# Unpacking layer 0's FP4 weights and the first mixing in one stage, with the mixing's products on VectorE

## The diff under test

One stage now holds both unpackings and the mixing, after the factors. VectorE's program interleaves them: a turn has one pair of experts' gate and up weights, one tile of the mixing, one pair's down weights and another tile, eight times; the seventeenth expert comes at the end. The three products of a tile are made by VectorE, and GpSimd only issues the loads of f. Words, scales and unpacked output have one buffer for each of the two weights. All loads and stores of weights are issued by SyncE, with the next pair's loads ahead of a pair's stores, and the scales of a pair come in one DMA in place of eight or six. Several mixing tiles are written in place of others (fm, um, logs and exact are gone).

```diff
+class Unpack:
+    def __init__(self, s, name, experts, words_dram, scales_dram, out_dram, mags, signs, mag_mask, sign_mask):
+        self.s, self.words_dram, self.scales_dram, self.out_dram = s, words_dram, scales_dram, out_dram
+        self.mags, self.signs, self.mag_mask, self.sign_mask = mags, signs, mag_mask, sign_mask
+        self.G, self.N = scales_dram.shape[0] // experts, words_dram.shape[1]
+        self.W = 16 * self.G
+        self.words, self.scales = s.sb(f"{name}_words", [P, self.N], INT32), s.sb(f"{name}_scales", [P, self.N])
+        self.out = s.sb(f"{name}_out", [P, 8, self.N])
+        self.loaded, self.stored, self.step, self.unpacked = (
+            s.sem(f"{name}_{n}") for n in ("loaded", "stored", "step", "unpacked"))
+    def load(self, sp, n, count=2):
+        rows, groups = count * self.W, count * self.G
+        sp.dma_start(self.words[0:rows, :], self.words_dram[bass.ds(n * 2 * self.W, rows), :]).then_inc(self.loaded, 16)
+        sp.dma_start(self.scales[0:rows, :],
+                     self.scales_dram[bass.ds(n * 2 * self.G, groups), :].unsqueeze(1).broadcast_to([groups, 16, self.N]))\
+          .then_inc(self.loaded, 16)
+    def unpack(self, dve, n, count=2):
+        rows, N, mag, sign = count * self.W, self.N, self.mags, self.signs
+        w = self.words[0:rows, :]
+        masked = lambda m: m[0:rows, :].broadcast_to([rows, N])
+        part = lambda m: m[0:rows, 0:N]
+        dve.wait_ge(self.loaded, 32 * n + 32)
+        dve.scalar_tensor_tensor(part(mag[0]), w, 2, masked(self.mag_mask), ALU.logical_shift_left, ALU.bitwise_and)
+        dve.scalar_tensor_tensor(part(sign[0]), w, 4, masked(self.sign_mask), ALU.logical_shift_left, ALU.bitwise_and)
+        dve.scalar_tensor_tensor(part(mag[1]), w, 2, masked(self.mag_mask), ALU.logical_shift_right, ALU.bitwise_and)
+        dve.tensor_tensor(part(sign[1]), w, masked(self.sign_mask), ALU.bitwise_and).then_inc(self.step, 1)
+        dve.wait_ge(self.step, 2 * n + 1)
+        for odd in range(2):
+            last = dve.tensor_tensor(part(mag[odd]), part(mag[odd]), part(sign[odd]), ALU.bitwise_or)
+        last.then_inc(self.step, 1)
+        self.s.apart(dve, self.step, 2 * n + 2)
+        if not isinstance(n, int) or n > 0:
+            self.s.apart(dve, self.stored, 16 * 2 * self.G * n)
+        for odd in range(2):
+            codes = part(mag[odd]).bitcast(FP8).rearrange("p (n b) -> p b n", b=4)
+            last = dve.scalar_tensor_tensor(self.out[0:rows, odd::2, :], codes, 64.0,
+                                            self.scales[0:rows, :].unsqueeze(1).broadcast_to([rows, 4, N]), ALU.mult, ALU.mult)
+        last.then_inc(self.unpacked, 1)
+    def store(self, sp, n, count=2):
+        for e in range(count):
+            dst = self.out_dram[bass.ds(2 * n + e, 1), :, :].rearrange("e (a r) (k n) -> k r (e a) n", r=16, k=self.G)
+            for k in range(self.G):
+                rows = slice(16 * (self.G * e + k), 16 * (self.G * e + k + 1))
+                sp.dma_start(dst[k], self.out[rows, :, :]).then_inc(self.stored, 16)
...
+def open_stage(nc, name, xT, x_in, hT, ident, f_dram, decay_of, bonus_of, factor_of, experts, packed):
+    PAIRS = experts // 2
     LAST = TILES // 2 - 1
     with Stage(nc, name) as s:
-        f, fm, um, ek, ekv, euk, euv, nf, nb, df, db, den, logs, tmp, rec, exact = (
-            s.sb(n, [P, 2, SEQ]) for n in ("f", "fm", "um", "ek", "ekv", "euk", "euv", "nf", "nb", "df", "db",
-                                           "den", "logs", "tmp", "rec", "exact"))
+        f, ek, ekv, euk, euv, nf, nb, df, db, den, tmp, rec = (
+            s.sb(n, [P, 2, SEQ]) for n in ("f", "ek", "ekv", "euk", "euv", "nf", "nb", "df", "db",
+                                           "den", "tmp", "rec"))
         ps_num, ps_den = ([s.ps(f"{n}{j}", [P, SEQ]) for j in range(2)] for n in ("ps_num", "ps_den"))
         f_in = [s.sem(f"f_in{j}") for j in range(2)]
         clipped, exps, products, sigmoids, scans = (s.sem(n) for n in ("clipped", "exps", "products", "sigmoids", "scans"))
         den_sums, num_sums, floored, inverted = (s.sem(n) for n in ("den_sums", "num_sums", "floored", "inverted"))
         tmp_done, h_done, refined = s.sem("tmp_done"), s.sem("h_done"), s.sem("refined")
+        mags, signs = ([s.sb(f"{n}{odd}", [P, 768], INT32) for odd in range(2)] for n in ("mag", "sign"))
+        mag_mask, sign_mask = s.sb("mag_mask", [P, 1], INT32), s.sb("sign_mask", [P, 1], INT32)
+        masks = s.sem("masks")
+        gate_up, down = (Unpack(s, n, experts, *part, mags, signs, mag_mask, sign_mask)
+                         for n, part in zip(("gate_up", "down"), packed))
         @block.sync
         def _(sp):
-            for j in range(2):
-                sp.dma_start(f[:, j, :], f_dram[:, j * SEQ:(j + 1) * SEQ]).then_inc(f_in[j], 16)
-            with sp.Fori(1, TILES // 2) as i:
-                for j in range(2):
-                    n = 2 * i + j
-                    sp.wait_ge(products, 2 * n - 2)
-                    sp.dma_start(f[:, j, :], f_dram[:, bass.ds(n * SEQ, SEQ)]).then_inc(f_in[j], 16)
+            gate_up.load(sp, 0)
+            down.load(sp, 0)
+            def turn(i, count):
+                for unit in (gate_up, down):
+                    sp.wait_ge(unit.unpacked, i + 1)
+                    unit.load(sp, i + 1, count)
+                    unit.store(sp, i)
+            turn(0, 2)
+            with sp.Fori(1, PAIRS - 1) as i:
+                turn(i, 2)
+            turn(PAIRS - 1, 1)
+            for unit in (gate_up, down):
+                sp.wait_ge(unit.unpacked, PAIRS + 1)
+                unit.store(sp, PAIRS, 1)
+            for unit in (gate_up, down):
+                sp.wait_ge(unit.stored, 16 * unit.G * experts)
         @block.scalar
         def _(act):
             def exponents(i, j):
                 n = 2 * i + j
                 act.wait_ge(clipped, 2 * n + 1)
-                after(act, products, 2 * n - 2)
-                act.activation(ek[:, j, :], fm[:, j, :], ACT.Exp).then_inc(exps, 1)
+                act.activation(ek[:, j, :], ek[:, j, :], ACT.Exp).then_inc(exps, 1)
                 act.wait_ge(clipped, 2 * n + 2)
-                after(act, den_sums, n - 1)
-                act.activation(euk[:, j, :], um[:, j, :], ACT.Exp).then_inc(exps, 1)
             def invert(i, j):
                 n = 2 * i + j
                 act.wait_ge(floored, n + 1)
                 after(act, tmp_done, n - 1)
-                act.activation(logs[:, j, :], den[:, j, :], ACT.Ln).then_inc(inverted, 1)
+                act.activation(rec[:, j, :], den[:, j, :], ACT.Ln).then_inc(inverted, 1)
                 act.wait_ge(inverted, 2 * n + 1)
-                act.activation(rec[:, j, :], logs[:, j, :], ACT.Exp, scale=-1.0).then_inc(inverted, 1)
+                act.activation(rec[:, j, :], rec[:, j, :], ACT.Exp, scale=-1.0).then_inc(inverted, 1)
...
         @block.gpsimd
         def _(pool):
-            def make_h(i, j):
+            def load_f(i, j):
                 n = 2 * i + j
-                pool.wait_ge(tmp_done, n + 1)
-                tile = bass.ds(n * SEQ, SEQ)
-                pool.tensor_tensor(hT[:, tile], hT[:, tile], tmp[:, j, :], ALU.mult).then_inc(h_done, 1)
-            def make_products(i, j):
-                n = 2 * i + j
-                pool.wait_ge(exps, 2 * n + 1)
-                after(pool, scans, 4 * n - 4)
-                pool.tensor_tensor(ekv[:, j, :], ek[:, j, :], f[:, j, :], ALU.mult).then_inc(products, 1)
-                pool.wait_ge(exps, 2 * n + 2)
-                after(pool, num_sums, n - 1)
-                pool.tensor_tensor(euv[:, j, :], euk[:, j, :], f[:, j, :], ALU.mult).then_inc(products, 1)
-            pool.wait_ge(sigmoids, TILES)
-            make_products(0, 0)
-            make_products(0, 1)
-            make_h(0, 0)
+                after(pool, products, 2 * n - 2)
+                pool.dma_start(f[:, j, :], f_dram[:, bass.ds(n * SEQ, SEQ)]).then_inc(f_in[j], 16)
+            load_f(0, 0)
+            load_f(0, 1)
             with pool.Fori(1, LAST + 1) as i:
-                make_products(i, 0)
-                make_h(i - 1, 1)
-                make_products(i, 1)
-                make_h(i, 0)
-            make_h(LAST, 1)
+                load_f(i, 0)
+                load_f(i, 1)
...
             def clip(i, j):
                 n = 2 * i + j
                 dve.wait_ge(f_in[j], 16 * i + 16)
-                after(dve, exps, 2 * n - 2)
-                dve.tensor_scalar(fm[:, j, :], f[:, j, :], 30.0, None, ALU.min).then_inc(clipped, 1)
-                dve.tensor_scalar(um[:, j, :], f[:, j, :], bonus_of[:, bass.ds(n, 1)], 30.0, ALU.add, ALU.min)\
+                after(dve, den_sums, n - 1)
+                dve.tensor_scalar(ek[:, j, :], f[:, j, :], 30.0, None, ALU.min).then_inc(clipped, 1)
+                dve.tensor_scalar(euk[:, j, :], f[:, j, :], bonus_of[:, bass.ds(n, 1)], 30.0, ALU.add, ALU.min)\
```

(79 more changed lines are left out.)

## The program it belongs to

```python
x: (4, 512, 512) f32 = batch, time, channel;  side f of the same shape;  cond (4, 128)
for each of four layers:
    h = sigmoid(x) * mixing(f)        # elementwise, per channel a scan over time, forward and backward
    x = x + FFN_layer(h)              # sparse experts (layers 0, 1, 3), float8 layer (2)

mixing (tf = sigmoid(sum of cond), per batch; decay = exp(-exp(w)) * (0.5 + 0.5 * tf)):
    ek = exp(min(f, 30)); ekv = ek * f; euk = exp(min(u + f, 30))
    nf, df = forward scans of ekv, ek:   a = a * decay + ekv_t ;  b = b * decay + ek_t
    nb, db = the same, backward
    num = nf + nb - ekv + euk * f
    den = df + db - ek + euk
    out = sigmoid(x) * num / max(den, 1e-8) * (0.8 + 0.2 * tf)

layer 0's weights (17 experts, 16 and a shared one), packed 8 codes of 4 bits to an int32:
    codes = packed >> (0, 4, .., 28) & 15
    w = FP4_LUT[codes] * scales       # one scale for 128 input rows
```

## The kernel as it stood

| what | us |
|---|---|
| median of the timed runs | 3448.34 |
| the profiled execution's own time; its span | 3448.05; 3446.5 |
| unpacking gate and up: first to last DVE instruction | 18.4 to 165.2 |
| unpacking down: the same | 187.5 to 273.4 |
| factors: first load issued, last load in, last DVE instruction | 281.0, 283.5, 286.6 |
| first mixing: sigmoids; first scan; last product | 288.6 to 297.0; 299.0; 470.9 to 472.1 |
| routing of layer 0: first instruction | 472.9 |
| DMA share of 60 to 80, of 200 to 220, of 340 to 360 us | 0.98, 0.88, 0.09 |
| DVE busy in the same three stretches of 20 us | 13.45, 16.35, 19.12 |
| stored by one pair of experts: gate and up; down | 8 x 384 KB; 6 x 256 KB |

### Its profile

The page is one execution under the profiler, slowest core; times in us unless marked ns, Lnnn a source line. Parts: engine busy times, 40 slices in busy tenths (PEclk is TensorE's granted clock), DMA queues, the critical chain, the costliest instruction groups (busy, mean ns, idle before and its releaser), DMA issues. The chain is left out here.

```text
span 3446.5 us, 46077 instructions
## 1 busy us (share of the span) xinstructions
PE 2182.8 (63%) x8935; PEld 1130.9 (33%) x8936; DVE 2084.6 (60%) x3308; ACT 1231.0 (36%) x2532; POOL 1607.5 (47%) x1810
## 2 busy tenths in 40 slices
PE   0004661299999999941411068888567767559996
PEld 0001231155555555520201034444233333323332
DVE  5667962188888888855675446556367777711111
ACT  0003210154444444410011057777666666411111
POOL 0003524565655665656057446666634544223332
PEclk9999875599999999975655589999788888779998
DMA  7972045557567665446733266656453222059996
GB/s 210 210 169 66 24 200 215 218 153 198 145 203 211 174 209 143 120 132 188 311 103 115 78 210 208 184 172 200 130 171 107 79 53 69 14 139 262 261 258 169
DMA packets 230746, 558.59 MB, mean 162 GB/s; under 512 B 75773, under 2 KB 100990, under 8 KB 223108
## 3 DMA queue, kind: packets, MB, share of 16 engines
q1 hardware_dynamic: 144868, 317.70, 29.3%
q0 software_dynamic: 61744, 187.20, 19.8%
q10 hardware_dynamic: 24048, 52.70, 6.4%
HBM read 636.95 MB, written 289.52 MB: 269 GB/s over the span
## 5 line engine op out<-in xcount | busy, mean ns | idle before, releaser
L1630 PE MATMUL tiles_ps_g<-tiles_wgu,tiles_xgT 128*128 (+1 forms) x2056 | 617.9, 437 | 29.3 <-issue 12.8
L1649 PE MATMUL tiles_ps_y<-tiles_wd,tiles_midT 128*128 (+2 forms) x1222 | 512.6, 537 | 0.5
L1630 PEld LDWEIGHTS tiles_ps_g<-tiles_wgu,tiles_xgT 128*128 128x128 f32 (+2 forms) x2056 | 282.3, 144 | 226.4 <-issue 105.6
L2049 POOL TENSOR_TENSOR all_hT<-all_hT 128x512 f32<-128x512 f32 x192 | 326.1, 1708 | 55.8 <-DVE all_hT L1974 48.3
L1598 POOL DMA_DIRECT2D l_y_rows<-tiles_y x289 | 162.3, 561 | 297.5 <-DVE tiles_y L1752 277.0
L833 POOL DMA_INDIRECT l_x_rows<-send_rows,send_picked x208 | 212.1, 1019 | 139.2 <-DVE send_picked L801 76.1
L1630 PE MATMUL tiles_ps_u<-tiles_wgu,tiles_xgT 128*128 x776 | 266.1, 486 | 0.0
L1015 POOL DMA_INDIRECT l_x_rows<-chain_rows,chain_picks x128 | 133.1, 1040 | 273.5 <-DVE chain_run L1377 239.4
L1693 ACT ACTIVATE tiles_sil<-tiles_ps_g 128x384 f32<-128x384 f32 (+1 forms) x161 | 68.4, 425 | 490.4 <-PE tiles_ps_u L1630 314.3
L1649 PEld LDWEIGHTS tiles_ps_y<-tiles_wd,tiles_midT 128*128 128x128 f32 (+2 forms) x1222 | 170.2, 150 | 161.9 <-issue 136.2
L1583 POOL DMA_INDIRECT out_rows<-tiles_y,tiles_ids x64 | 91.2, 1425 | 261.4 <-DMA out_rows<-tiles_y,tiles_ids 236.6
(11 more groups left out here) (327 smaller groups left out, 4828.1 us busy)
## 6 DMA issues: line engine op xcount, KB each, us to landing
tiles_wgu<-l_gate_up SPq DMA_DIRECT2D x97, 1536.0 KB
tiles_wd<-l_down SPq DMA_DIRECT2D x97, 768.0 KB
tiles_wgu<-l_gate_up_bf SPq DMA_DIRECT2D x192, 384.0 KB
l_x_rows<-route_zeros SPq DMA_DIRECT2D x24, 2048.0 KB, 29.6
tiles_wgu<-in_l_gate_up SPq DMA_DIRECT2D x64, 768.0 KB
tiles_wd<-l_down_bf SPq DMA_DIRECT2D x192, 192.0 KB
l_gate_up<-unpack_gate_up_out ACTq DMA_DIRECT2D x68, 384.0 KB
tiles_xg<-l_x_rows SPq DMA_DIRECT2D x97, 256.0 KB, 2.9
```

Source lines behind the costliest of these rows:

```text
L1630: last = pe.matmul(ps[b][:, 0:hi - lo], xgT[t.j][:, kt, :], home(wgu, at, kt)[:, lo:hi], start=kt == 0, stop=kt == CT - 1)
L1649: last = pe.matmul(ps_y[t.j % 2][:, :], midT[t.j][:, c, :], home(wd, at, c), start=c == 0, stop=c == IC - 1)
L2049: add = lambda a, b: pool.tensor_tensor(a, a, b, ALU.add).then_inc(self.sums, 1)
```

## On the chip

The kernel now needs 2.6% less time.

The changed kernel takes 3361.39 us (median; 3358.82 to 3363.12) beside 3449.06 us for the kernel before in the same comparison: ratio 0.9743, 95% interval 0.9727 to 0.976, so some 88 us or 2.6% faster. The forecast was 3369 us.

What follows compares the result with a forecast made beforehand. VectorE was to bound the joint stage: start at 32 us, 349 us of work, 5 of small waits and 6 at the end put routing near 392 us, 81 us earlier. Predicted 3369 us, range 3350 to 3398.

Steps and rivals of the forecast that it cites:

- What the unpacking waited for: Gate and up unpacking before the change: claimed bound by its stores, DMA share 0.98, VectorE busy 13.45 of 20 us.
- VectorE bounds the joint stage: Joint stage: VectorE should bound all of it, with 27 us of transfers beneath a 41 us turn; single buffers should do.
- The strongest case against: Joint stage: unpacking waits for whole transfers, turn 68 us, stage 578 us, kernel about 3600 us; chance of slower 0.03.
- VectorE's sum: Joint stage: 184.4 us for nine pairs of each weight plus 165 us for 16 mixing tiles, together 349 us.
- 5 us of small waits: Joint stage: allowance added to VectorE's 349 us of work before the routing starts.
- The products cost VectorE less than GpSimd did: Mixing tiles: three products add 2.0 us a tile, while losing the slowing beside GpSimd saves 2.4 us.
- The start and the end of the stage: Joint stage: VectorE starts at 32 us, factors' loads landing about 18; last store and barrier take 6 us.
- The forecast's own sum: Whole kernel: routing starts near 392 us, 81 us earlier, later stages untouched; stated time 3369 us.

## Looking back

### Why the prediction was right, and which step missed

**The main cause.** The unpacking waits for its transfers and the mixing does not, and one VectorE program now fills the waits of the first with the second. With all unpacking put ahead of the mixing in the same joint stage (and two small waits a pair added, of which the one between two pairs made 3.5 us in all), VectorE waited 54.1 us for stores, and the kernel took 3417.03 us in place of 3361.39. In the changed kernel it waited for no weights' transfer at all. That is 51.5 of the 86.8 us by which the routing of layer 0 begins earlier.

**What the unpacking waited for (partly wrong).** The forecast said that the gate and up unpacking was bound by its stores. In the kernel before VectorE's waits inside the two unpackings ended with loads of scales, 34.7 us for gate and up and 9.1 us for down, and only 1.7 us with a store, while the DMA share was 0.93 (40 to 160 us, gate and up). So the limit was the transfers together. With a pair's loads issued ahead of its stores, and the weights unpacked one pair behind the other, the waits ended with stores. The forecast's sum does not hang on it.

**The account of the 86.8 us**, by the routing's start in one trace of each of four kernels: before 472.96; with the products on VectorE and nothing else changed 463.38; with one joint stage in sequence 437.59; interleaved 386.12. So 9.6 us come from the products, 25.8 from the single stage, 51.5 from the interleaving.

**VectorE bounds the joint stage (right).** The forecast put the transfers of 27 us beneath a turn of 41 us. The turn took 41.4 us, with VectorE busy 335.9 of 349.8 us and a DMA share of 0.62. The strongest case against, that single buffers and one queue make each unpacking wait for its whole transfer (about 3600 us), did not come: the next conversion of a weight is a whole turn away, so one buffer has most of 41 us to empty. Even with nothing between the pairs it did not: a pair of both weights then took 27.6 us at a DMA share of 0.90, near the 27 us of the separate stages, and not VectorE's 20.5 us and the transfers one after the other.

**VectorE's sum (right, but for its small waits).** 184.4 us for nine pairs of each weight and 10.3 us for each of 16 tiles made 349 us, and 5 us of small waits were added, 354 in all. The chain took 349.8 us, waits included, so this term was mis-sized by 4.2 us. The tile measured 10.2 us in the kernel with the products moved alone. The waits ahead of each tile's last division step (5.1 us in all, 5.9 in the kernel before) were already in the tile's measured pace. Those inside the unpackings were not: gate and up took 12.32 us and down 8.58 for the forecast 12.12 and 8.37, some 3.7 us more over nine pairs. It is luck that this was made up: the rest of the chain came out about 3 us under its sum. The tiles gave 0.1 us each of it, and the last tile's wait of 1.4 us for ScalarE in the kernel before was gone, since an unpacking lay in it.

**The products cost VectorE less than GpSimd did (right).** The forecast set 2.0 us of products against 2.4 us of slowing. Measured: 2.04 us, of which 0.23 us is the wait of the product with the sigmoid for its input, against 2.6 us. Alone the move made the kernel 10.4 us faster (3436.55 for 3446.95, by the interval 4 to 14 us); undone alone in the joint stage it made it 9.8 us slower (3371.16 for 3361.39). The Trainium skill, page "SBUF — State Buffer", section "Who interferes with whom", says that a VectorE instruction with two inputs in SBUF contends with a GpSimd instruction that reads SBUF. The trace agrees: with the products on GpSimd a backward scan took 2.22 us and the mask of a weight 2.01 us, and without them 1.20 and 0.95 us.

**The start and the end of the stage (mis-sized, by 3.2 and 1.5 us).** With the 4.2 us of the chain these are the terms that missed, by little. The forecast let VectorE start at 32 us, as if the factors' loads landed at 18 us as the first weights' did. They landed at 15.3 us; in the kernel before, sixteen small loads of scales were queued in that stretch with the first weights, which may be the difference, though no run tested it, and VectorE started at 28.8. The end of the stage took 7.5 us for the forecast 6. In sum the routing began at 386 us for the forecast 392: 3.2 and 4.2 us less, 1.5 more. Behind it the traced execution took 2.4 us less than the kernel before. The forecast's own sum, 3448.3 less 81, gives 3367 us, and it stated 3369 with no term for the other 2; less these 8.3 us it gives the traced execution's 3359 us, some 2 below the median.

**Where the 25.8 us of the single stage lie.** The forecast had them in its sum without naming them as a cause. With the products moved and the stages kept, VectorE unpacked nothing and mixed nothing from 166.8 to 186.6 us, while the first unpacking's stores drained and the second's loads arrived, and from 273.1 to 298.65, for the last stores, the factors, the table loads and the sigmoids. With one stage in sequence the factors lie under x's load, the sigmoids come ahead of everything, and the first scan follows the last unpacking without a gap (272.74, 272.78). For those 19.8 + 25.6 us it pays 10.4 us of later start (28.7 for 18.3) and 9.1 us for a longer unpacking, now with one buffer and one queue (244.1 us for 148.4 + 86.5), which leaves 25.9. From the first scan to the routing the two take 164.7 and 164.8 us. These are differences of two traces; no run took the parts one by one.

### What to carry to other kernels

When one stage waits for transfers and the next for an engine, put both into one program of that engine, and add up that engine's work alone: here 349 us of forecast chain were 349.8. Check that the transfers of a turn are shorter than the turn. Here they were 27 us in a turn of 41, and one buffer for each stream was enough, since the other work gave it the time to empty. And before work goes from a full engine to an idle one, look whether the idle one blocks it: here GpSimd, given the products, took 2.0 us a tile off VectorE and cost it 2.6 us.

### What the runs showed of the hardware

- VectorE and GpSimd did not share the pace where they met: each stood still while the other worked. In the joint stage with the products on GpSimd a VectorE scan was recorded from 107.16 to 109.38 us, 2.22 us for 1.20; GpSimd's product before it ended at 108.30. GpSimd's next product (128x512) was recorded from 108.26 to 110.44 us, of which 1.06 us came after the scan had ended. So the 2.2 us of both engines in the kernel before were each about twice the work. The Trainium skill, page "SBUF — State Buffer", section "Who interferes with whom", calls the pair of ports that the two engines share an exclusive lock, and these starts and ends agree.
- Half the partitions cost VectorE the same: the two conversions of the down weights took 4.49 us together on 48 partitions and 4.49 on 96, those of gate and up 6.62 us on 64 and 6.63 on 128.
- TensorE's granted clock was 0.67 over the joint stage, where TensorE was busy 151 of 350 us, and 0.87 over the mixing before, where it was busy 117 of 172 us. VectorE waited for nothing of TensorE's in either, and from the routing to the end the clock was 0.83 in both traces.
